# Second-layer step with paired row halves, joined statistics, and a reordered start of the expert stage

## The edit

- `scoresT1` and `scores1` take a pair of head groups `q` in place of one group; the two groups' heads lie in different 64-row halves of `QT` and `KT`, and their matmuls alternate. The bf16 scores of the even groups go to PSUM bank 5 in place of bank 0.
- The orders of calls in `step1` on TensorE, ScalarE and VectorE are changed accordingly. The mean and variance for the second layer's first normalization are computed for four tiles at a time ahead of the loop, no longer one a step.
- In the expert stage the experts' row lists are made in parts of 2, 3 and 3 experts (before: 3, 3, 2); twelve matmuls whose result nobody reads are put ahead of the first expert; the first expert's second product and weighting go ahead of the next expert's; four gathers are issued ahead instead of five, the others behind a scatter.

```diff
-        PARTS = ((0, 3), (3, 6), (6, E))
+        PARTS = ((0, 2), (2, 5), (5, E))
+        WARM = 12
-        SB = (0, 2)
+        SB = (5, 2)
 # TensorE
-            def scoresT1(b, g):
-                pe.wait_ge(S["c_m"], b * NG + max(g + 1, 3))
-                if later(b) or g >= 2:
-                    pe.wait_ge(S["c_e"], b * NG + g - 1)
+            def scoresT1(b, q):
+                if later(b) or q:
+                    pe.wait_ge(S["c_e"], b * NG + 2 * q)
                 for i in range(GH):
-                    h = head1(g, i)
-                    nc.tensor.matmul(PS[:, g % 2, 128 * i:128 * i + 128], KT[rows64(h), h // 2, :], ...)
-                pe.wait_ge(S["c_dg"], b * NG + g + 1)
-                mm = nc.tensor.matmul(bank(g % 2), onesb[:, :], diag[:, GH * g:GH * g + GH, :], ...)
-                mm.then_inc(S["c_sT"], 1)
+                    for g in (2 * q, 2 * q + 1):
+                        h = head1(g, i)
+                        nc.tensor.matmul(PS[:, g % 2, 128 * i:128 * i + 128], KT[rows64(h), h // 2, :], ...)
+                for g in (2 * q, 2 * q + 1):
+                    pe.wait_ge(S["c_dg"], b * NG + g + 1)
+                    mm = nc.tensor.matmul(bank(g % 2), onesb[:, :], diag[:, GH * g:GH * g + GH, :], ...)
+                    mm.then_inc(S["c_sT"], 1)
             def values1(b, g):
                 if g == 0:
                     pe.wait_ge(S["c_v"], b * 2 + 2)
+                    pe.wait_ge(S["c_m"], b * NG + 3)
-            def scores1(n, g):
-                if g >= 2:
-                    pe.wait_ge(S["c_m"], n * NG + g - 1)
+            def scores1(n, q):
+                if q:
+                    pe.wait_ge(S["c_m"], n * NG + 2)
                 elif later(n):
-                    if g == 0:
-                        pe.wait_ge(S["c_e"], n * NG - 1)
-                    else:
-                        pe.wait_ge(S["c_m"], n * NG)
-                pe.wait_ge(S["c_qkT"], n * 4 + 3 + g // 2)
+                    pe.wait_ge(S["c_o"], n * NG - 1)
+                    pe.wait_ge(S["c_m"], n * NG)
+                pe.wait_ge(S["c_qkT"], n * 4 + 3 + q)
+                ... (the two groups alternate as in scoresT1)
 # TensorE, step1
                 if attn:
                     scoresT1(b, 0)
-                    scoresT1(b, 1)
                 ... turn_o1(t, 1, 7)
-                    scoresT1(b, 2)
                 ... turn_x1(m), values1 0 and 1, project1 0 and 1, project_o1
+                if attn:
+                    scoresT1(b, 1)
                 if front1:
                     project1(m, 2)
-                    scoresT1(b, 3)
                     project1(m, 3)
-                    turn1(n, 0, front1)
                     values1(b, 2)
+                    turn1(n, 0, front1)
                 ...
                     turn1(n, 3, front1)
                     scores1(n, 0)
-                    scores1(n, 1)
                     value_proj1(n, 0)
-                    scores1(n, 2)
+                    value_proj1(n, 1)
                 ... gate
-                    value_proj1(n, 1)
-                    scores1(n, 3)
+                    scores1(n, 1)
 # TensorE, experts
             pe.wait_ge(ld_wE, 32)
+            for _ in range(WARM):
+                nc.tensor.matmul(bank(1), onesb[:, :], diag[:, 0:GH, :], start=True, stop=True)
             turn_e(0)
             hidden_e(0)
+            out_e(0)
             turn_e(1)
-            out_e(0)
 # ScalarE, step1
                     squares(m, 0)
+                    squares(m, 1)
                     exps(2)
-                    squares(m, 1)
-                    squares(m, 2)
                     exps(3)
+                    squares(m, 2)
                     squares(m, 3)
                     turned(n, 0)
-                    turned(n, 1)
-                    turned(n, 2)
-                    turned(n, 3)
                 ... x3T
+                    turned(n, 1)
+                    turned(n, 2)
+                    turned(n, 3)
 # VectorE
-            def stats1(m):
-                V.bn_stats(st[:, 0, :], X[:, m, :]).then_inc(S["c_st"], 1)
-                ... V.bn_aggr(mv[:, 0, :], st[:, 0, :]).then_inc(S["c_mv"], 1)
+            def stats1(n):
+                dve.wait_ge(S["b_x2"], n + 1)
+                ... bn_stats and bn_aggr of tiles 4n to 4n + 3 into st1, mv1
             def norm1(m):
-                ... waits for c_rs and c_mv of m
-                V.tensor_scalar(xn[:, :], xb, mv[:, 0, 0:1], rstd[:, 0:1], ALU.subtract, ALU.mult)
+                V.tensor_scalar(xn[:, :], X[:, m, :], mv1[:, bass.ds(m, 1), 0], rstd1[:, bass.ds(m, 1)], ...)
 # VectorE, step1: from  keep_h, stats1, scale_qk 0, scale_qk 1, norm1, scale_qk 2, hidden1, scale_o 0,
 #   scale_qk 3, reduce_sq 0, add x3, reduce_sq 1, scale_o 1, ...
 # to  norm1, keep_h, scale_qk 0, scale_qk 1, hidden1, scale_o 0, scale_o 1, scale_qk 2, reduce_sq 0,
 #   scale_qk 3, reduce_sq 1, add x3, ...
 # VectorE, experts
             gained(0)
-            for e in range(E):
+            weigh(0)
+            gained(1)
+            for e in range(1, E):
                 if e + 1 < E:
                     gained(e + 1)
-                if e:
+                if e > 1:
                     weigh(e - 1)
 # GpSimd: norm_x1 for four tiles at a time, ahead of the loop; experts:
-            ahead = 5
+            ahead = 4
             for e in range(E):
-                if e + ahead < E:
-                    gather(e + ahead)
                 ... scatter(e)
+                if e + ahead < E:
+                    gather(e + ahead)
```

More of the change, by code:

```diff
@@ L142, in cond_seq_kernel @@
         fB = sb("fB", [128, 512])
+        st1 = sb("st1", [128, 4, 6])
+        mv1 = sb("mv1", [128, B, 2])
+        veps1 = sb("veps1", [128, B])
+        rstd1 = sb("rstd1", [128, B])
         sq = sb("sq", [128, 2, 512])
@@ L511, in rows64 @@
                 return slice(64 * (h % 2), 64 * (h % 2) + 64)
-            def scoresT1(b, g):
-                pe.wait_ge(S["c_m"], b * NG + max(g + 1, 3))
-                if later(b) or g >= 2:
-                    pe.wait_ge(S["c_e"], b * NG + g - 1)
+            def scoresT1(b, q):
+                if later(b) or q:
+                    pe.wait_ge(S["c_e"], b * NG + 2 * q)
                 for i in range(GH):
-                    h = head1(g, i)
-                    nc.tensor.matmul(PS[:, g % 2, 128 * i:128 * i + 128], KT[rows64(h), h // 2, :],
-                                     QT[rows64(h), h // 2, :], start=(i == 0), stop=False, skip_group_check=True)
-                pe.wait_ge(S["c_dg"], b * NG + g + 1)
-                mm = nc.tensor.matmul(bank(g % 2), onesb[:, :], diag[:, GH * g:GH * g + GH, :], start=False, stop=True,
-                                      skip_group_check=True)
-                mm.then_inc(S["c_sT"], 1)
+                    for g in (2 * q, 2 * q + 1):
+                        h = head1(g, i)
+                        nc.tensor.matmul(PS[:, g % 2, 128 * i:128 * i + 128], KT[rows64(h), h // 2, :],
+                                         QT[rows64(h), h // 2, :], start=(i == 0), stop=False, skip_group_check=True)
+                for g in (2 * q, 2 * q + 1):
+                    pe.wait_ge(S["c_dg"], b * NG + g + 1)
+                    mm = nc.tensor.matmul(bank(g % 2), onesb[:, :], diag[:, GH * g:GH * g + GH, :], start=False,
+                                          stop=True, skip_group_check=True)
+                    mm.then_inc(S["c_sT"], 1)
             def values1(b, g):
@@ L581, in value_proj1 @@
                 split_product(bank(4 - j), hv, 2 * H1 * HD1 + 512 * j).then_inc(S["c_vp"], 1)
-            def scores1(n, g):
-                if g >= 2:
-                    pe.wait_ge(S["c_m"], n * NG + g - 1)
+            def scores1(n, q):
+                if q:
+                    pe.wait_ge(S["c_m"], n * NG + 2)
                 elif later(n):
-                    if g == 0:
-                        pe.wait_ge(S["c_e"], n * NG - 1)
-                    else:
-                        pe.wait_ge(S["c_m"], n * NG)
-                pe.wait_ge(S["c_qkT"], n * 4 + 3 + g // 2)
-                for i in range(GH):
[L593 to L596, removed]
+                    pe.wait_ge(S["c_o"], n * NG - 1)
+                    pe.wait_ge(S["c_m"], n * NG)
+                pe.wait_ge(S["c_qkT"], n * 4 + 3 + q)
+                for i in range(GH):
+                    for g in (2 * q, 2 * q + 1):
+                        h = head1(g, i)
+                        mm = nc.tensor.matmul(PS[:, SB[g % 2], 128 * i:128 * i + 128], hi(QT[rows64(h), h // 2, :]),
+                                              hi(KT[rows64(h), h // 2, :]), start=True, stop=True)
+                        if i == GH - 1:
+                            mm.then_inc(S["c_s"], 1)
             def turn_o1(t, j, at):
@@ L636, in step1 @@
                     turn_o1(t, 1, 3)
-                if attn:
-                    scoresT1(b, 2)
                 if front1:
```

(61 more changed lines are left out.)

## What the kernel has to compute

```python
# layer 2, per sequence (16 heads of 64)
h = _ln(x, ln1_g, ln1_b) + shift
qkv = (h @ Wqkv.T)
q = _ln(q, qn_g, qn_b); k = _ln(k, kn_g, kn_b)      # per head
attn = softmax(q @ k.T / sqrt(64))
x = x + (attn @ v) @ Wout.T
# expert stage, over all 2048 rows: 8 experts, each takes its top 256 rows
gate = softmax(tok @ Wgate.T)
vals, idx = top_k(gate.T, 256)
g = _ln(tok[idx], mlp_g, mlp_b)
y = gelu(g @ fc1s.T + b1s) @ fc2s.T + b2s
tok = tok.at[idx].add(y * vals)
```

## The kernel as it stood

| what | value |
| --- | --- |
| time, median of 3 runs | 616.02 us (615.49 to 616.23) |
| profiled execution | 614.87 us, its span 613.1 us |
| PE busy | 519.3 us (85%), 3993 matmuls |
| PE weight load busy | 388.6 us (63%) |
| DVE busy | 397.6 us (65%) |
| POOL busy | 305.3 us (50%) |
| ACT busy | 285.5 us (47%) |
| chain that ended last | PE 63%, issue 13%, DVE 11%, POOL 7%, DMA 3% |

### One profiled run, no edit

How to read it: one execution, slowest core, us unless ns; L and a number is a source line. 1 busy time by engine, 2 the same in 40 slices (tenths; PEclk the granted TensorE clock), 3 DMA queues, 4 the chain that set the end, 5 groups by cost and what they waited for, 6 DMA issues and landing times.

```text
span 613.1 us, 12797 instructions
## 1 busy us (share of the span) xinstructions
PE 519.3 (85%) x3993; PEld 388.6 (63%) x3993; DVE 397.6 (65%) x1000; ACT 285.5 (47%) x540; POOL 305.3 (50%) x368
## 2 busy tenths in 40 slices
PE   3888888887999999999999999999999994428920
PEld 2455555544446788878887888888887883317920
DVE  3577777775767768776777677867886526682310
ACT  1444444554456665566556655665557421003400
POOL 1433333324158665676558655766577200027754
PEclk9999999996999999999999999999999995558975
DMA  8400000000120000000000000000000004002221
GB/s 305 183 1 0 0 0 0 0 2 1 34 105 2 1 1 2 1 0 0 0 0 0 0 0 0 0 0 0 0 0 0 1 2 143 0 14 48 40 26 17
DMA packets 10920, 14.18 MB, mean 23 GB/s; under 512 B 912, under 2 KB 9488, under 8 KB 10512
## 3 DMA queue, kind: packets, MB, share of 16 engines
q1 hardware_dynamic: 8080, 11.71, 5.5%
q0 software_dynamic: 2816, 2.16, 2.6%
HBM read 10.66 MB, written 3.21 MB: 23 GB/s over the span
## 4 chain that ended last, share of the span: by engine, by line
PE 63%; issue 13%; DVE 11%; POOL 7%; DMA 3%; ACT 2%; DVEq 1%; SPq 0%; POOLq 0%; ACTq 0%
PE PS L307 9%; PE PS L521 9%; PE PS L536 7%; PE PS L546 4%; PE PS L618 3%; PE PS L341 3%; PE PS L550 3%; PE PS L547 3%; DVE mneg L1052 3%; PE PS L330 3%; PE PS L761 3%; PE PS L524 3%; PE PS L773 2%; PE PS L594 2%; PE PS L724 2%
## 5 line engine op out<-in xcount | busy, mean ns | idle before, releaser
L1616 POOL TENSOR_TENSOR rq<-sse,mhalf 128x8 f32<-128x8 f32 x64 | 105.2, 1644 | 7.9 <-POOL sse L1612 5.7
L521 PE MATMUL PS<-QT,KT 64*128 64x128 f32 x512 | 73.9, 285 | 0.0
L521 PEld LDWEIGHTS PS<-QT,KT 64*128 64x128 f32 x512 | 61.7, 187 | 14.6 <-issue 14.4
L1690 POOL TENSOR_TENSOR diag<-identb,mneg 128x512 bf16<-128x512 bf16 x64 | 66.1, 1055 | 3.9 <-DVE mneg L1243 3.9
L879 ACT ACTIVATE qr<-PS 128x512 f32<-128x512 f32 x64 | 38.5, 602 | 60.1 <-DVE qn L1234 43.7
L536 PE MATMUL PS<-Va,EX 128*128 128x65 f32 x512 | 62.5, 270 | 0.0
L536 PEld LDWEIGHTS PS<-Va,EX 128*128 128x128 f32 x512 | 61.2, 192 | 1.1
L1226 DVE TENSOR_REDUCE ss<-sq 128x8 f32<-128x512 f32 x64 | 43.6, 682 | 21.6 <-ACT sq L882 21.6
L910 ACT ACTIVATE EX<-PS 128x512 f32<-128x512 f32 x64 | 38.4, 600 | 40.0 <-PE PS L524 40.0
L1234 DVE TENSOR_TENSOR qn<-qr,rq 128x512 f32<-128x512 f32 x64 | 55.7, 891 | 1.0
L1627 POOL TENSOR_TENSOR Km<-kb,K 128x512 bf16<-128x512 bf16 x16 | 16.8, 1047 | 67.3 <-DVE kb L1046 67.3
(11 more groups left out here) (205 smaller groups left out, 1167.6 us busy)
## 6 DMA issues: line engine op xcount, KB each, us to landing
FC<-in_fc SPq DMA_DIRECT2D x2, 2048.0 KB, 11.8
FC<-in_wqkv SPq DMA_DIRECT2D x1, 1536.0 KB, 8.3
rows<-R SPq DMA_DIRECT2D x1, 1088.0 KB, 6.2
out<-X SPq DMA_DIRECT2D x1, 1024.0 KB, 5.1
X<-in_x SPq DMA_DIRECT2D x1, 896.0 KB, 7.2
W<-in_w SPq DMA_DIRECT2D x2, 256.0 KB, 8.2
Wout<-in_wout SPq DMA_DIRECT2D x1, 512.0 KB, 9.4
B2S<-in_b2s SPq DMA_DIRECT2D x1, 512.0 KB, 10.3
```

The costliest lines, as they stand in the source:

```text
L521: nc.tensor.matmul(PS[:, g % 2, 128 * i:128 * i + 128], KT[rows64(h), h // 2, :], QT[rows64(h), h // 2, :], start=(i == 0), stop=False, sk ...
L1616: Q.tensor_tensor(o, ve, mhalf[:, 0:w], ALU.pow).then_inc(s_out, 1)
L1690: Q.tensor_tensor(diag[:, GH * g:GH * g + GH, :], identb[:, :].unsqueeze(1).to_broadcast([128, GH, 128]), mneg[:, GH * g:GH * g + GH].unsq ...
```

## Timing with the edit

Run time went down by 3.0%.

The changed kernel takes 597.46 us (597.00 to 598.49, 4 runs) against 615.75 us for the kernel before in the same runs, a ratio of 0.9702 (95% interval 0.9688 to 0.9717). That is 18 us less; the forecast was 584 us, within 577 to 596. The profiled span fell from 613.1 to 595.8 us.

A forecast was written before the change was run, and what follows sets the result against it. TensorE was taken to bound the second layer's step, busy 19.85 of 19.95 us. From 616.0 us, minus 29 (steps), plus 1 (joined statistics), minus 4 (expert stage), the forecast was 584 us, within 577 to 596.

The forecast's parts named there:

- 29 us from the steps of the second layer: Second layer's loop: overlapping score matmuls, less new waits, save 1.8 us in each of 16 steps, 29 us.
- The argument from the bf16 scores: Second layer's scores: bf16 halves overlap (eight matmuls 0.24 us, four 0.22), so a float32 pair would cost about 1.0 us.
- 0.3 us a step for the waits: Second layer's step: values soon after the first pair and transposes waiting for ScalarE cost 0.3 us a step.
- the joined statistics cost perhaps 1 us once: Ahead of the second layer's loop: computing the statistics jointly costs perhaps 1 us, once.
- the expert stage saves 4 us: Expert stage: earlier first expert and faster hidden matmuls, less one more round holding gathers, save 4 us.
- The terms of the 4 us: Expert stage: twelve matmuls 1.9 us, smaller first part 0.6, weighing expert 0 earlier 2.5, one more gather round 0.6 back.
- The other side: Float32 halves do not overlap, steps lose 0.5 us each, expert stage saves 4 us: 620 us; chance of slower 0.04.

## Looking back

### Why the prediction was right in direction and wrong in size

The forecast was 584 us and the time is 597.46 us. The sum had three gains or costs: 29 us from the steps of the second layer, 1 us lost to the joined statistics, 4 us from the expert stage. All three were mis-sized on the same side. By the traces the steady steps gave 22.7 us where 27 were due, step 0 lost 3.7 us where it should have gained 1.8, the stretch ahead of it lost 1.8 us where 1 was allowed, and the expert stage gave 0.1 us instead of 4.

**The main cause of the gain was named rightly.** The kernel is faster because matmuls on rows 0 to 63 and matmuls on rows 64 to 127 now overlap in the float32 scores. Two groups of four take 0.97 us to issue, where one took 0.96; the forecast said about 1.0. With each group again followed by its own diagonal matmul, and all else as changed, the kernel took 619.23 us against 615.75 before, which is no gain at all. With the halves next to each other but not alternating it took 610.07 us and a pair 1.52 us. So of about 22 us, some 9 come from putting the two groups side by side and some 13 from alternating them. About 0.2 of the 1.2 us that a pair saves is no overlap: a change between matmuls over 64 and over 128 rows takes some 0.09 us, and a pair has two fewer. The forecast had no term for it, and no run parts it from the overlap. The argument from the bf16 scores was weaker than it looked: those eight had stood in turn, not alternating, and had overlapped fully (0.24 us for eight, 0.22 for four), while float32 matmuls in turn overlap only in part. The forecast gave no reason to alternate them, although the change does so.

The Trainium skill, "TensorE: Matmul & The Clock Gate", section "The mechanism" of the part on row and column tiling, says that a weight load overlaps with matmuls in flight only when its row group is another one. By that rule a group that stands alone gains nothing and alternating groups gain most, and the float32 rows agree: 0.96 us for a group alone, 0.97 us for two alternating.

**Step "0.3 us a step for the waits": it was 0.6 us.** TensorE's busy time per step fell by 2.0 us, close to the 2.1 us forecast, and its idle time rose from 0.10 to 0.69 us (the changed kernel's trace lacks some matmul records; these numbers are from a trace of the same second layer that has them all). The step shrank by 1.45 us, not 1.8. Over the stretch of the other steps the gain is 22.7 us where 1.8 us for each of 15 steps had promised 27. The forecast named two of the places, the values (matmuls idle for 0.17 us) and the transposes that wait for a square on ScalarE (0.21 us); the projection's wait for VectorE's `h` (0.08 us) and 0.12 us ahead of the transposes of `o` it did not have. Part of the idle time comes with the new order alone: with each group followed by its own diagonal matmul, where the scores took as long as before, TensorE was idle for 0.33 us a step, with the time of its missing records taken off. The rest surfaced when its work shrank. No run took a single one of these waits away, so what each costs is not shown.

**Step "the joined statistics cost perhaps 1 us once": they cost about 5 us in step 0, and possibly 1.3 us ahead of it.** VectorE did the statistics of sequences 12 to 15, and waited for GpSimd, before it normalized sequence 2. TensorE was idle for 3.29 us, and then the granted clock was 0.50 until 210 us, so that step 0 took 21.95 us instead of 18.24. With those statistics and their wait put behind step 0 the clock stayed at 1.00, the step took 16.49 us and the kernel 592.33 us, 5.1 us less. Of the 5.5 us between the two steps 2.9 are the longer wait and 2.5 came after it, at the low clock. The forecast had the wait itself too small and did not count what the clock does after a wait. The other 1.3 us is read from the two traces only: ahead of the loop the second sequence's projection waits 2.04 us for VectorE's `h` where it waited 0.75, and in that wait VectorE does the mean and variance of a joined block, 1.2 us long. No run took that away. In the profiles of all five variants the clock fell behind this wait as well; in the one with the statistics put behind step 0 it was 0.58 over 4 us, and the way to the first float32 score took 1.6 us more than in the changed kernel's profile, where the clock held.

**Step "the expert stage saves 4 us": it saves nothing that the times resolve.** With the old expert stage put back the kernel took 598.60 us, with the new one 597.46, and the intervals overlap. The terms of the 4 us (they add up to 4.4), by the traces: the smaller first part gave 0.64 us (0.6 forecast). The twelve matmuls did raise the clock to 1.00, but they ended 1.4 us before the first gathered rows came; by the time the hidden matmuls ran the clock was back at 0.50, and they took 3.65 us, so 0.1 of the 1.9 us came. With twenty unread matmuls in place of twelve the clock held, the hidden matmuls took 1.97 us, and the kernel 597.06 us, which is not told apart from 597.46. Doing the first expert whole moved its scatter 2.1 us forward relative to the first gather, but it also held up the second expert's hidden matmuls, which began 8.12 us behind the first's instead of 6.57. And with four gathers ahead instead of five, four rounds of the scatter chain instead of two have gathers in them (6.4 us against 5.9), where the forecast counted one more. From first to last scatter the chain grew from 42.20 to 44.96 us and took back all of it.

**The other side.** The forecast gave 4% to a slower kernel, at 620 us, by float32 halves that do not overlap. That condition did not hold. The run that took the overlap away gave 619.23 us, but that the two times are close is luck: the 620 us had 0.5 us a step lost to the new order and 4 us gained in the expert stage, while in that run the steady steps were 2.2 us shorter in all than before, the expert stage gained nothing, and step 0 and the stretch ahead of it lost 6.2 us.

### What to carry to other kernels

Where matmuls use half of the rows, put those of the other half between them one by one: side by side gave some 40% of the gain here, alternating the rest. Keep matmuls over all rows from standing between them. A one-time wait in front of a loop costs more than its length if TensorE's clock falls in it; look for what TensorE waits on in the first step, and move block work that serves later steps behind it. In a chain of dependent transfers an earlier first link is worth only as much as the second link is ready for.

### What the runs showed of the hardware

- Eight bf16 matmuls of 128 columns over both halves took 0.23 to 0.24 us in turn and alternating alike, and four over one half 0.22 us. In float32 a group alone took 0.96 us, two groups alternating 0.97 us and two in turn 1.52 us. A bf16 group is four records and a float32 group eight. In turn, the second bf16 group's first load started 0.01 us behind the first group's, the second float32 group's 0.55 us behind, together with the sixth of eight. So the difference may lie in the number of records ahead and not in the type; no run parts the two.
- A change between float32 matmuls over 64 rows and the bf16 diagonal matmul over 128 took some 0.09 us in either direction (0.32 us against 0.23 behind the diagonal matmul, 0.20 against 0.11 ahead of it).
- TensorE's granted clock fell from 1.00 to 0.50 after an idle stretch of 3.29 us, with TensorE busy again for some 2 us by then, and in two other variants within idle stretches of 2.75 and 2.10 us at the same place. Behind a wait of 2.04 to 2.05 us ahead of the loop it held in one profile and fell in others. It fell too after twelve matmuls that had just raised it, when 1.4 us and 0.7 us of idle time with two short transposes between followed. After twenty matmuls, with gaps of 0.42 and 0.73 us, it held.
